# Identity transposes around the first layer norm, and a narrow FFN's norm by token pairs

## The edit

In the first norm PE runs 16 identity transposes ahead of the transposes of half 0, 22 between the two halves, and 2 behind them. They go to bank 3, and nobody reads them. In the narrow FFN's norm of half 1, the two token pairs are normalised apart: the statistics and roots of the first pair are made as soon as its residual is there, its normalising is put ahead of the residual of the second pair, and its four transposes ahead of two products that nobody reads (there were five). Half 1 of this norm is transposed into banks 6 and 7 in place of 2 and 3. Two of the sums of half 1 move ahead of the normalising of the following norm (half 0).

```diff
-T_BANK = (4, 0, 0, 4, 0)
+T_BANKS = ((4, 5, 6, 7), (0, 1, 2, 3), (0, 1, 6, 7), (4, 5, 6, 7), (0, 1, 2, 3))
+BY_PAIRS = ((NORM_EXPAND, 1),)
...
@@ POOL
-            rstds(NORM_EXPAND, 1, 0)
+            for part in range(2):
+                rstds(NORM_EXPAND, 1, 0, part)
...
@@ PE
-                    for t in range(HT):
-                        last = pe.transpose(bank[T_BANK[n] + KC * i + c][:, t * P:(t + 1) * P],
+                    for t in range(HT) if (norm, i) not in BY_PAIRS else (2, 3):
+                        last = pe.transpose(bank[T_BANKS[n][KC * i + c]][:, t * P:(t + 1) * P],
...
+            def first_pair_transposes(norm, i):
+
+                n = T_OF_NORM[norm]
+                pe.wait_ge(norm_done, norm * TT + HT * i + 2)
+                for c in range(KC):
+                    for t in range(2):
+                        pe.transpose(bank[T_BANKS[n][KC * i + c]][:, t * P:(t + 1) * P],
+                                     n_tok[:, HT * i + t, c * P:(c + 1) * P], ident[:])
...
-            for i in range(IB):
-                transposes(NORM_IN, i)
+            def keep_array_busy_early(products):
+
+                for _ in range(products):
+                    pe.transpose(bank[3][:, 0:P], ident[:], ident[:])
+
+            keep_array_busy_early(16)
+            transposes(NORM_IN, 0)
+            keep_array_busy_early(22)
+            transposes(NORM_IN, 1)
+            keep_array_busy_early(2)
...
             expand_out(0)
-            keep_array_busy(5)
+            first_pair_transposes(NORM_EXPAND, 1)
+            keep_array_busy(2, 5)
             transposes(NORM_EXPAND, 1)
-            keep_array_busy(1)
+            keep_array_busy(1, 5)
             expand_in(1)
...
@@ DVE, in residual1
                 norm_bn(NORM_EXPAND, n, x_tok)
-                if n % 2:
-                    norm_aggr(NORM_EXPAND, n // 2)
+                if n >= 2:
+                    norm_aggr(NORM_EXPAND, 1, n - 2)
+                elif n == 1:
+                    norm_aggr(NORM_EXPAND, 0)
...
@@ DVE, in order
             sums(0, range(7, PAIRS))
+            norm_apply(NORM_EXPAND, 1, x_tok, n_tok, part=0)
             residual1(3)
-            norm_apply(NORM_EXPAND, 1, x_tok, n_tok)
+            norm_apply(NORM_EXPAND, 1, x_tok, n_tok, part=1)
             residual2(0)
             xT_los(T_EXPAND, 1)
             residual2(1)
+            sums(1, range(2))
             norm_apply(NORM_PROJECT, 0, x_tok, n_tok)
-            sums(1, range(4))
+            sums(1, range(2, 4))
             xT_los(T_PROJECT, 0)
```

More of the change, by code:

```diff
@@ L100, with rstd_count, tokens_of @@
 HT = TT // IB
+BY_PAIRS = ((NORM_EXPAND, 1),)
+def rstd_count(norm, s, part=None):
+    last = (norm, s)
+    halves = [(n, i) for n in range(norm + 1) for i in range(IB) if (n, i) <= last]
+    count = sum(2 if half in BY_PAIRS else 1 for half in halves)
+    return count - 1 if last in BY_PAIRS and part == 0 else count
+def tokens_of(s, part=None):
+    if part is None:
+        return range(s * HT, (s + 1) * HT)
+    return range(s * HT + 2 * part, s * HT + 2 * part + 2)
 MH = P // DH
@@ L747, in x_centres, with rstds @@
                 pool.tensor_tensor(centre[:, half], zeros[:], scaled_mean[:, half], ALU.subtract).then_inc(centre_done, 1)
[L749 to L753, removed]
+            def rstds(norm, s, which_eps, part=None):
+                tokens = tokens_of(s, part)
+                at, n = slice(tokens[0], tokens[-1] + 1), len(tokens)
+                pool.wait_ge(stats_done, norm * TT + tokens[-1] + 1)
+                pool.tensor_tensor(var_eps[:, at], mv[:, at, 1], eps[:, which_eps, 0:n], ALU.add)\
                     .then_inc(eps_added, 1)
-                pool.wait_ge(eps_added, norm * 2 + s + 1)
-                pool.tensor_tensor(rstd[:, half], var_eps[:, half], neg_half[:], ALU.pow)\
+                pool.wait_ge(eps_added, rstd_count(norm, s, part))
+                pool.tensor_tensor(rstd[:, at], var_eps[:, at], neg_half[:, 0:n], ALU.pow)\
                     .then_inc(rstd_done, 1)
@@ L890, in xT_his @@
                         act.wait_ge(xT_full, 4 * n + k + 1)
-                        act.activation(xT[0][:, c, at], bank[T_BANK[n] + k][:], ACT.Copy).then_inc(xT_hi_done, 1)
+                        act.activation(xT[0][:, c, at], bank[T_BANKS[n][k]][:], ACT.Copy).then_inc(xT_hi_done, 1)
                     elif c:
@@ L895, in xT_his @@
                         for to in (xT[0][:, c, at], gtmp[n][:, k, :]):
-                            act.activation(to, bank[T_BANK[n] + k][:], ACT.Identity, bias=beta[:, c:c + 1],
+                            act.activation(to, bank[T_BANKS[n][k]][:], ACT.Identity, bias=beta[:, c:c + 1],
                                            scale=gamma[:, c:c + 1]).then_inc(last_affine, 1)
@@ L1133, in x_cols, with keep_array_busy @@
                 return lambda part, c: xT[part][:, c, lo:hi]
-            for i in range(IB):
-                transposes(NORM_IN, i)
+            def keep_array_busy(products, idle=7):
+                for _ in range(products):
+                    pe.matmul(bank[idle][:], ident16[:], wkv0[0][:, 0, :], start=True, stop=True)
+            def keep_array_busy_early(products):
+                for _ in range(products):
+                    pe.transpose(bank[3][:, 0:P], ident[:], ident[:])
[4 more added lines that the diff above has]
+            keep_array_busy_early(2)
             pe.wait_ge(split_kv.done, 1)
@@ L1309, in difference @@
                     row_product(n, ks_negated[g], False, True).then_inc(rows_full, 1)
-            def keep_array_busy(products):
-                for _ in range(products):
-                    pe.matmul(bank[7][:], ident16[:], wkv0[0][:, 0, :], start=True, stop=True)
             pe.wait_ge(attT0_done, 4)
@@ L1523, in norm_bn, with norm_aggr @@
                     dve.bn_stats(bn[:, t, :], src[:, t, :]).then_inc(bn_done, 1)
-            def norm_aggr(n, s):
-                dve.wait_ge(bn_done, n * TT + (s + 1) * HT)
+            def norm_aggr(n, s, part=None):
+                dve.wait_ge(bn_done, n * TT + tokens_of(s, part)[-1] + 1)
                 carry_wait()
-                for t in range(s * HT, (s + 1) * HT):
+                for t in tokens_of(s, part):
                     dve.bn_aggr(mv[:, t, :], bn[:, t, :]).then_inc(stats_done, 1)
@@ L1535, in norm_stats, with norm_apply @@
                 norm_aggr(n, s)
-            def norm_apply(n, s, src, dst, first=None):
-                dve.wait_ge(rstd_done, n * 2 + s + 1)
-                for t in range(s * HT, (s + 1) * HT):
+            def norm_apply(n, s, src, dst, first=None, part=None):
+                dve.wait_ge(rstd_done, rstd_count(n, s, part))
+                for t in tokens_of(s, part):
                     to = dst[:, t if first is None else t - s * HT, :]
@@ L1548, in xT_los @@
                     k = KC * i + c
-                    src = gtmp[n][:, k, :] if n in gtmp else bank[T_BANK[n] + k][:]
+                    src = gtmp[n][:, k, :] if n in gtmp else bank[T_BANKS[n][k]][:]
                     at = slice(i * NB, (i + 1) * NB)
@@ L1556, in xT_los @@
                         dve.wait_ge(xT_full, 4 * n + k + 1)
-                        dve.tensor_scalar(src, bank[T_BANK[n] + k][:], gamma[:, c:c + 1], beta[:, c:c + 1],
+                        dve.tensor_scalar(src, bank[T_BANKS[n][k]][:], gamma[:, c:c + 1], beta[:, c:c + 1],
                                           ALU.mult, ALU.add).then_inc(first_affine, 1)
@@ L1838, in _ @@
                 dve.wait_ge(xT_full, k)
-                dve.tensor_copy(xT[0][:, c, 0:NB], bank[T_BANK[T_ROUTER] + c][:]).then_inc(xT_hi_done, 1)
+                dve.tensor_copy(xT[0][:, c, 0:NB], bank[T_BANKS[T_ROUTER][c]][:]).then_inc(xT_hi_done, 1)
             xT_los(T_ROUTER, 0)
```

## The program it belongs to

```python
x = x + attn0(_layernorm(x))        # has its own layer norm (gamma, beta) inside; linear attention, then a GELU FFN
x = x + ffn0(_layernorm(x))         # the narrow FFN
x = x + attn1(_layernorm(x))        # softmax attention with latent keys and values
x = x + moe(_layernorm(x))          # eight experts

def _layernorm(x, eps=1e-05):
    m = mean(x, axis=-1); v = var(x, axis=-1)
    return (x - m) / sqrt(v + eps)

def ffn0(x, Win, bin_, W1, b1, W2, b2, Wout, bout):
    s = einsum('btd,dm->btm', x, Win) + bin_        # 256 -> 64
    h = relu(s[..., None] * W1 + b1)                # 64 x 16
    g = einsum('btmh,mh->btm', h, W2) + b2          # 16 -> 1 for each of the 64
    return einsum('btm,md->btd', g, Wout) + bout    # 64 -> 256
```

## Baseline

| | before |
|---|---|
| time, median of 3 runs | 477.38 us (477.34 to 477.45) |
| the profiled execution's own time | 478.05 us |
| its span, slowest core | 476.3 us (cores 473.8 to 476.3) |
| PE busy | 430.1 us, 90% |
| DVE busy | 337.2 us, 71% |
| ACT busy | 266.8 us, 56% |
| POOL busy | 160.2 us, 34% |
| chain that ended last | PE 55%, DVE 33%, ACT 5%, issue 3%, DMA 2%, POOL 1% |

### Its profile

The page is one execution under the profiler, slowest core; times in us unless marked ns, Lnnn a source line. Parts: engine busy times, 40 slices in busy tenths (PEclk is TensorE's granted clock), DMA queues, the critical chain, the costliest instruction groups (busy, mean ns, idle before and its releaser), DMA issues.

```text
span 476.3 us, 7062 instructions; the slowest of 8 cores (473.8 to 476.3 us)
## 1 busy us (share of the span) xinstructions
PE 430.1 (90%) x2636; PEld 202.9 (43%) x2636; DVE 337.2 (71%) x677; ACT 266.8 (56%) x470; POOL 160.2 (34%) x166
## 2 busy tenths in 40 slices
PE   1699999999778989989989899899899999999996
PEld 1348746657334321212212122123255666556655
DVE  5644475846787899999999999967664963344435
ACT  1674255276355455888888888897635322322240
POOL 2898826992417100001010010154033322322240
PEclk9988888888888766999999999999999999999999
DMA  7994000000101124100000000000000000000002
GB/s 211 249 276 112 1 0 1 1 0 1 45 1 33 54 71 106 30 0 25 2 23 26 0 25 2 23 3 2 0 1 1 0 1 1 2 0 1 1 0 89
DMA packets 16596, 16.94 MB, mean 36 GB/s; under 512 B 2865, under 2 KB 15026, under 8 KB 16562
## 3 DMA queue, kind: packets, MB, share of 16 engines
q1 hardware_dynamic: 16406, 16.38, 12.4%
q10 hardware_dynamic: 156, 0.11, 0.1%
HBM read 12.16 MB, written 1.05 MB: 28 GB/s over the span
## 4 chain that ended last, share of the span: by engine, by line
PE 55%; DVE 33%; ACT 5%; issue 3%; DMA 2%; POOL 1%; SPq 1%; DVEq 0%; ACTq 0%; POOLq 0%
PE bank L1110 38%; DVE row_max L1756 24%; PE bank L1214 4%; ACT r L1054 3%; PE bank L1394 3%; PE bank L1293 2%; PE bank L1124 2%; PE bank L1382 2%; DVE r L1663 2%; DMA r<-in_L_attn_wv_dram 2%; PE bank L1404 2%; DVE r L1542 1%; PE bank L1168 1%; PE bank L1192 1%; PE bank L1156 1%
## 5 line engine op out<-in xcount | busy, mean ns | idle before, releaser
L1054 ACT ACTIVATE r<-bank 128x512 f32<-128x512 f32 x256 | 131.2, 599 | 23.0 <-PE bank L1382 22.7
L1756 DVE TENSOR_REDUCE row_max<-bank 128x1 f32<-128x512 f32 x236 | 142.7, 683 | 1.3 <-PE bank L1293 1.3
L1382 PE MATMUL bank<-q_stack,k_stack 64*128 64x512 f16 x256 | 76.0, 391 | 12.5 <-ACT r L1054 8.2
L1293 PE MATMUL bank<-k_stack,q_stack 64*128 64x512 f16 x256 | 84.7, 406 | 2.4 <-DVE row_max L1756 0.8
L1394 PE MATMUL bank<-r 128*32 128x512 f32 x512 | 69.2, 613 | 2.0 <-ACT r L1054 0.9
L864 POOL TENSOR_TENSOR r<-r 128x512 f16<-128x512 f32 x32 | 37.4, 1171 | 75.8 <-ACT r L1072 74.3
L1065 ACT ACTIVATE r<-bank 128x512 f32<-128x512 f32 x32 | 19.0, 597 | 76.0 <-PE bank L1110 76.0
L1382 PEld LDWEIGHTS bank<-q_stack,k_stack 64*128 64x128 f16 x256 | 18.2, 94 | 87.8 <-ACT r L1054 73.5
L1825 DVE TENSOR_TENSOR r<-r,bank 128x512 f32<-128x512 f32 x32 | 22.0, 686 | 46.3 <-PE bank L1110 45.1
L1110 PE MATMUL bank<-xT,wg_hi 128*128 128x512 f16 x128 | 43.3, 379 | 0.0
L1110 PE MATMUL bank<-xT,wu_hi 128*128 128x512 f16 x128 | 43.3, 379 | 0.0
(11 more groups left out here) (236 smaller groups left out, 713.5 us busy)
## 6 DMA issues: line engine op xcount, KB each, us to landing
k_stack<-in_L_ffn_Wg_dram SPq DMA_DIRECT2D x1, 2048.0 KB, 13.6
q_stack<-in_L_ffn_Wu_dram SPq DMA_DIRECT2D x1, 2048.0 KB, 20.2
q_stack<-r SPq DMA_DIRECT2D x18, 64.0 KB, 2.3
k_stack<-r SPq DMA_DIRECT2D x18, 64.0 KB, 2.3
x_tok<-in_L_attn_x_dram SPq DMA_DIRECT2D x4, 256.0 KB, 3.9
wd_hi<-in_L_attn_w_dram SPq DMA_DIRECT2D x1, 1024.0 KB, 10.3
wd_lo<-in_L_attn_w_dram SPq DMA_DIRECT2D x1, 1024.0 KB, 13.7
r<-in_L_ffn_Wd_dram SPq DMA_DIRECT2D x4, 256.0 KB, 3.0
```

The lines of the kernel that those rows point to most:

```text
L1054: act.activation(probs[:, tile % P_SLOTS, :], col_bank((exp_done, tile + 1))[:], ACT.Exp, scale=SCALE).then_inc(exp_done, 1)
L1293: return pe.matmul(bank[row_bank[n]][:], qs[rows, g, hh % PH, it * P:(it + 1) * P], keys[rows, hh % PH], start=first, stop=last)
L1382: pe.matmul(col_bank((exp_done, tile + 1))[:], ks[rows, g, hh % PH, jt * P:(jt + 1) * P], qs[rows, g, hh % PH, ib * NB:(ib + 1) * NB], sta ...
L1756: dve.tensor_reduce(row_max[:, u % 2, it, hh, jb:jb + 1], bank[row_bank[n]][:], AX_X, ALU.max)\
```

## Measured

New time over old: 0.995, so faster.

The change made the kernel faster by about half a per cent: the ratio to the kernel before is 0.995, with a 95% interval of 0.9928 to 0.9972. Of 477.38 us that is 2.4 us less, 1.3 to 3.4. Executions in which one die of the chip clearly fell behind the other are left out of the ratios, for the kernel after four of 20, at 480.3 to 481.2 us; nine of 20 of the kernel before took 479.6 to 481.6 us, and which of them were left out is not on record. The size of the gain is therefore better read from the repeat in the experiments, 2.0 us. The profiled execution took 475.89 us, where that of before took 478.05.

A forecast was written before the change was run, and what follows sets the result against it. PE waits for DVE around the first norm; the work behind is bound by PE. Gain 2.7 us less 0.8 for the earlier lower grant, narrow FFN zero: 477.4 - 1.9 = 475.5 us, range 474.2 to 477.0.

The forecast's parts named there:

- The transposes of half 1 and the first products at the upper level: First layer norm: with the pause filled, eight transposes take about 1.0 us, nine products 1.95 instead of 3.84; gain 2.7 us.
- The earlier fall of the grant: Behind the first norm: PE's lower grant starts earlier, making 18 products dearer by 0.047 us each, 0.8 us lost.
- the case for slower: Lower grant from the first product; early sums delay the next norm 1.2 us; 477.9 us. Chance of slower 0.08.
- The loads cap the gain at about 2 us: Linear attention: loads come no earlier, ACT's numerator copy follows a split awaiting a DMA; about 2 us get through.
- The token pairs save as much as they delay: Narrow FFN's norm: half the 1.38 us normalising moves ahead of the residual, delaying as much as it saves; zero, within 0.4 us.
- The two early sums make the next norm late, and that cancels: Narrow FFN: sums fill the wait, but relus end after the roots; next norm late, later sums done; zero, within 0.4 us.

The follow-up runs named there:

- the first four experiments: Kernel before with 40 identity transposes, 476.66 us; kernel after without them, 477.68; also sums back, 478.06; kernel before with 22 and 2 transposes, 476.43; kernel before 478.26.

## Looking back

### Why the prediction was right in size and wrong in some of its parts

The main cause of the gain is that PE comes out of the wait of the first layer norm at the upper of its two clock levels. With the 40 identity transposes alone the kernel took 476.66 us against 478.26, 1.6 us less; with 24 of them, without the 16 ahead of the transposes of half 0, it took 476.43, 1.8 us less. The whole change in a repeat took 476.48 against 478.47, 2.0 us less. The change to the narrow FFN's norm alone, which the prediction counted as nothing, within 0.4 us, gave 0.6 us (477.68 against 478.26). How much of it is left in the whole change is not shown: 2.0 us and 1.6 to 1.8 lie within the noise of each other.

- **The transposes of half 1 and the first products at the upper level: right in kind, too large in size.** Forecast were 1.0 us for the eight transposes and 0.22 us for a product; measured 1.09 and 0.22 (0.59 us for two that overlap, where it was 1.06). The Trainium skill, page "TensorE: Matmul & The Clock Gate", section "What's actually happening", says that the throttled clock is the default and activity releases it. The traces agree: 0.43 us for a product of 512 columns after a pause of 5.14 us (the 1.2 GHz level), 0.22 after one filled with 22 identity transposes (the 2.4 GHz level). But the nine products at the lower level, from which the forecast of 2.7 us was made, were the count on the one core whose rows were read. In the profiles of four kernels without identity transposes, 32 cores, they were two to nine, 6.1 in the mean, so the gain came to about 1.9 us: 0.9 for the eight transposes, less 0.2 for the two behind them, and 6.1 x 0.21 = 1.3 for the products.
- **The earlier fall of the grant (the share of its clock that PE is allowed, 0.81 after the fall) gives 0.8 us back: too large.** Forecast were 18 more products at the dear pace, 0.26 instead of 0.22 us each. On core 1 the fall came 1.0 us earlier, and 45 of the 72 products between the first norm and the linear attention's numerators were dear in both kernels. The fall varies from core to core: 24.3 to 28.7 us on those 32 cores, 22.3 to 25.9 us on the 24 cores of three further profiles with the transposes. In none did it begin with the first product, as the case for slower had it. In the mean the cores had 39.1 dear products without and 42.3 with the transposes, three more, some 0.15 us. From the first transpose of half 1 to the numerators they took 25.55 and 23.83 us, 1.7 us less. So the net of 1.9 us came close by luck: a gain some 0.8 us too large stood against a loss some 0.65 us too large.
- **The loads cap the gain at about 2 us: right in kind, but not fixed at 2 us.** On core 2, which kept the full grant (1.00) in the profile of the kernel after, the numerators began at 37.88 us, and PE stood 3.22 us in them. That core's timeline:

```profile
37.88 2.58 PE L1210 MATMUL bank<-r 128*128 128x136 f32 x20 [0.39 <-DVE r L1639]
...
39.74 3.62 ACT L893 ACTIVATE wu_hi<-q_stack 128x4096 f16<-128x4096 f32 x1 [4.16 <-DMA q_stack<-in_L_ffn_Wu_dram]
43.26 0.66 ACT L930 ACTIVATE r<-bank 128x272 f32<-128x272 f32 x2
...
43.69 3.05 PE L1210 MATMUL bank<-r 128*128 128x136 f32 x12 [3.22 <-ACT r L930]
```

  ACT's copies wait behind a weight's split, which waits for a DMA; the lead of 4.3 us at the start of the numerators (42.15 on the same core before) was 0.2 us at their last product, the clock having fallen too in the stop. On cores 6 and 7, where it did not fall there, 2.2 of 3.3 and 3.1 of 4.4 us got through. The cores at 0.81 came at 39.7 to 41.0 us and lost nothing there but for one, which lost 0.5 us.
- **The token pairs save as much as they delay: wrong.** The prediction set half the normalising ahead of the second pair's residual against the same half behind it. It left out what else halves: POOL's root takes 0.69 us for two tokens' columns where it took 1.02 for four, the aggregation behind the last residual has two steps instead of four, and only four of eight transposes are left between the last normalising and ACT's copy. With the pairs alone, without the two early sums, the stretch from the first residual of half 1 to the first row maximum behind the narrow FFN took 36.9 us on all eight cores, where it had taken 37.4.
- **The two early sums make the next norm late, and that cancels: wrong in the second half.** On core 1 of the kernel after the norm did start 0.8 us later than it could (roots ready at 128.68 us, start at 129.46). But ACT works in order: before, it could not make the third and fourth relu until the sums freed their buffers, and its copy of the transposed half stood behind them. The same core in the kernel before, with the root of the last point first:

```profile
121.54 1.02 POOL L756 TENSOR_TENSOR rstd<-var_eps,neg_half 128x4 f32<-128x4 f32 x1
...
129.95 1.38 DVE L1542 TENSOR_SCALAR r<-x_tok,mv,rstd 128x256 f32<-128x256 f32 x4 [1.41 <-POOL rstd L756]
...
131.82 1.67 ACT L940 ACTIVATE r<-r,vectors 128x512 f32<-128x512 f32 x2 [1.60 <-DVE r L1659]
...
133.40 1.06 ACT L891 ACTIVATE xT<-bank 128x512 f16<-128x512 f32 x2
```

  With the two sums ahead, the relus were through, and the copy started 2.2 us after the normalising (129.46 to 131.68) instead of 3.45 (129.95 to 133.40). This more than paid for the late start: with the sums early as well the stretch took 36.5 instead of 36.9 us where the clock held. The prediction's case for slower, in which the sums hold up the next norm by 1.2 us (added up there as 1.3), did not come.
- **What nobody had in the sum: PE's clock in the narrow FFN.** On some cores PE's clock falls to the lower level at 124 to 130 us. It does so in the kernel before too (two of eight cores), and with the pairs alone (two of eight), and there it cost nothing: all eight cores took the same time to the row maximum. The two early sums need the first product's relus at once, so with them the fall costs: with the norm's change alone four of eight cores fell there and took 37.4 to 38.1 us instead of 36.5, and in the profile of the repeat of the whole change five fell and took 37.4 to 37.7. With two more unread products in each gap of the norm none fell there, and the norm's change gained 0.9 us instead of 0.6. That these products kept the clock up is likely but not shown beyond one profile of each, and the whole change with them was not tried.

The total of 475.5 us came close (0.995 of 477.38 is 475.0; the repeat gained 2.0 us, the prediction 1.9) with some luck: two errors of the first part nearly cancelled, and the 0.6 us of the second, counted as nothing, are not clearly there in the whole.

### What to carry to other kernels

A wait of PE ahead of a dense stretch is paid for twice, and the second time is in the products behind it: fill the end of the wait. What ran before a stop of some 4 us brought nothing that shows (the 16 transposes ahead of half 0), and with 22 transposes in the wait two of 32 cores came out of a remaining stop of 2.2 us at the lower level again. Before counting products at one pace or the other, count them on every core: the core whose rows were read had nine at the lower level, the mean was six. When a norm is cut into halves, count every step of its chain that gets shorter, the roots, the aggregation and the transposes too, not only the one that moves. When an engine that works in order gets its inputs earlier, look at what stands behind them in its list: here a copy came forward by 1.2 us because two relus had left the queue ahead of it.

### What was not expected of the hardware

A fall of the grant to 0.81 is not common to a die. In the profiled execution of the kernel after, core 1 and core 3 belong to one die. First core 1 by stretches (the third number from the end is the granted clock):

```profile
core 1 of [0, 1, 2, 3, 4, 5, 6, 7], span 473.1 us
...
24.00:30.00 6.00, 6.00 (x25) 2.47 (x23) 2.77 (x9) 6.00 (x12) 6.00 (x2) 0.81 1.00 282
30.00:36.00 6.00, 6.00 (x26) 2.73 (x25) 2.52 (x6) 2.41 (x1) 6.00 (x8) 0.81 1.04 251
```

Then core 3, by the same stretches:

```profile
core 3 of [0, 1, 2, 3, 4, 5, 6, 7], span 468.1 us
...
24.00:30.00 6.00, 6.00 (x30) 2.73 (x28) 3.64 (x10) 5.85 (x12) 6.00 (x2) 1.00 0.96 261
30.00:36.00 6.00, 6.00 (x32) 3.15 (x31) 3.32 (x6) 3.62 (x1) 6.00 (x8) 1.00 1.10 301
```

The two run the same products at nearly the same time. In all 20 first executions of the kernel after the cores that kept the grant were neighbours in pairs (0 and 1, 2 and 3, and so on). The Trainium skill, page "TensorE: Matmul & The Clock Gate", section "Seeing it yourself", states that a peak-current limiter takes the whole die to 13/16 of the clock once three of its cores run dense matmuls. 13/16 is 0.8125, the level seen here; that it holds for the whole die differs from these rows, and the measurement decides. Half of the cores kept the full grant in the first executions of the kernel after, none of 40 in its repeat, and 10 of 264 in the runs of the kernel before beside the first four experiments; what decides it was not tried and stays open.

A full granted clock in a stretch does not mean the upper level: before, the stretch of 16 to 20 us shows 1.00 while the products in it took 0.43 us each. The level is read from how long a product takes.
